# A transformer layer with routed experts: scatters, shared chunks, row weights and tile lists rearranged

## The edit

The group 2 scatters are issued ahead of all rows back. Five shared chunks instead of three run ahead of the expert tiles. A scattered row grows from 129 to 130 words: the new word is the token's weight for that choice, with which ScalarE scales the expert's result as it evacuates it; VectorE then adds whole chunks unweighted. The tile list of group 0 is built in iteration 14 instead of 16, that of group 1 after the last iteration, and the row weights are computed earlier. The fetched expert results lie in two parts of KZ with room for all eight chunks, so no fetch waits for a combine. The tails are cleared after 16 loads instead of 33. The diff:

```diff
@@ -32,14 +32,14 @@
 SLOT0 = tuple(sum(SLOTS[:g]) for g in range(NG))
 SLX = max(SLOTS)
 NTILES = sum(SLOTS)
-W = D + 1
+W = D + 2
 NOWHERE = 1 << 20
 T = NT * P
 REGION = T + P
 ZROWS = SLOTS[NG - 1] * P
 XROWS = ZROWS + NE * REGION
 RING = 16
-SH1 = 3
+SH1 = 5
 CH = 512
 NCH = NB * S // CH
 CT = CH // P
@@ -124,6 +124,7 @@
         kz = KZ[:, :, :, :, :].rearrange("p n g j t -> p n (g j t)").bitcast(F32)
         XS = kz[:, 1, 0:RING * W].rearrange("p (n d) -> p n d", n=RING)
         YS = PR[:, :, :, :].rearrange("p n a t -> p (n a t)")[:, 0:RING * D].rearrange("p (n d) -> p n d", n=RING)
+        Y = [kz[:, n, :].rearrange("p (t k d) -> p t k d", t=NT // 2, k=2) for n in (0, 2)]
         XS_ID = XS.bitcast(mybir.dt.uint32)
         XN2_ID = XN2[:, :, :].bitcast(mybir.dt.int32)
         XT = tok[:, 0:3 * P].rearrange("p (n t) -> p n t", n=3)
@@ -133,8 +134,6 @@
         TSIL = vx_flat[:, 0:2 * F].rearrange("p (n f) -> p n f", n=2)
         THID = vx_flat[:, 2 * CH:2 * CH + 3 * F].rearrange("p (n f) -> p n f", n=3)
         WB = [vx_flat[:, at:at + 2 * F] for at in (2 * CH + 3 * F, 2 * CH + 5 * F, 2 * F)]
-        NY = NT // 2
-        Y = PR[:, :, :, :].rearrange("p n a t -> p (n a t)").rearrange("p (t k d) -> p t k d", t=NY, k=2)
         up_flat = up_raw[:, :, :].rearrange("p e f -> p (e f)")
         dn_flat = dn_raw[:, :, :, :].rearrange("p e v d -> p (e v d)")
 
@@ -203,7 +202,7 @@
         ge_ok = sem("ge_ok")
 
         zeros_ok = sem("zeros_ok")
-        zero_st = sem("zero_st"); id_ok = sem("id_ok"); back_ok = sem("back_ok")
+        zero_st = sem("zero_st"); mark_ok = sem("mark_ok"); back_ok = sem("back_ok")
         rt = sem("rt")
         sel_ok = sem("sel_ok"); rm_ok = sem("rm_ok"); rv_ok = sem("rv_ok")
         slot_ok = sem("slot_ok"); list_ok = sem("list_ok"); tail_ok = sem("tail_ok"); tail_st = sem("tail_st")
@@ -342,31 +341,25 @@
                 sp.wait_ge(qk_ok[g], 16 * STACKS * NB)
             sp.wait_ge(sb_ok, NB * H)
             for i in range(NTILES):
-                if i == SLOT0[NG - 1] - 12:
+                if i == RING:
                     clear_tails()
                 load(i)
 
             def fetch(c):
 
-                if c == 0:
-                    sp.wait_ge(pv_ok, NB * G)
-                    for n in range(RING):
-                        sp.wait_ge(ys_st[n], 16 * len(range(n, NTILES, RING)))
-                if c * CT >= NY:
-                    sp.wait_ge(cb_ok, 2 * (c - NY // CT) + 2)
-                at = c * CT % NY
-                sp.dma_start(Y[:, at:at + CT, :, :], ys_v[:, c * CT:(c + 1) * CT, :, :]).then_inc(y_ld[c], 16)
+                h, at = divmod(c * CT, NT // 2)
+                sp.dma_start(Y[h][:, at:at + CT, :, :], ys_v[:, c * CT:(c + 1) * CT, :, :]).then_inc(y_ld[c], 16)
 
             def store(c):
                 sp.wait_ge(cb_ok, 2 * c + 2)
                 sp.dma_start(out_v[:, c * CT:(c + 1) * CT, :], X[:, c * CT:(c + 1) * CT, :]).then_inc(out_ok, 16)
 
-            for c in range(NY // CT):
+            for n in range(RING):
+                sp.wait_ge(ys_st[n], 16 * len(range(n, NTILES, RING)))
+            for c in range(NCH):
                 fetch(c)
             for c in range(NCH):
                 store(c)
-                if c + NY // CT < NCH:
-                    fetch(c + NY // CT)
             sp.wait_ge(out_ok, 16 * NCH)
 
         @block.gpsimd
@@ -396,7 +389,6 @@
             def scatter(g, k, lo, hi):
 
                 if lo == 0 and k == 0:
-                    pool.wait_ge(slot_ok, g + 1)
                     pool.wait_ge(xn2_ok, sum(GB[:g + 1]))
                     pool.wait_ge(zero_st, 16 * len(ZERO_PARTS))
                 for t in range(GT0[g] + lo, GT0[g] + hi):
@@ -405,12 +397,20 @@
                         out_offset=bass.IndirectOffsetOnAxis(ap=SLOT[:, t, k:k + 1].bitcast(mybir.dt.uint32), axis=0),
                     ).then_inc(sc_st[g][k], 16)
 
-            def second_ids(g):
+            def first_marks(g):
+
+                pool.wait_ge(slot_ok, g + 1)
+                rows = slice(GT0[g], GT0[g] + GT[g])
+                pool.tensor_scalar(XN2[:, rows, D + 1], GW[:, rows, 0], 1.0, None, ALU.mult).then_inc(mark_ok, 1)
+                pool.wait_ge(mark_ok, 2 * g + 1)
+
+            def second_marks(g):
 
                 pool.wait_ge(sc_st[g][0], 16 * GT[g])
                 lo, hi = GT0[g], GT0[g] + GT[g]
-                pool.tensor_scalar(XN2_ID[:, lo:hi, D], cst[:, C_ID + lo:C_ID + hi], 1.0, None, ALU.add).then_inc(id_ok, 1)
-                pool.wait_ge(id_ok, g + 1)
+                pool.tensor_scalar(XN2_ID[:, lo:hi, D], cst[:, C_ID + lo:C_ID + hi], 1.0, None, ALU.add)
+                pool.tensor_scalar(XN2[:, lo:hi, D + 1], GW[:, lo:hi, 1], 1.0, None, ALU.mult).then_inc(mark_ok, 1)
+                pool.wait_ge(mark_ok, 2 * g + 2)
 
             def rows_back(i):
 
@@ -477,13 +477,14 @@
                 if i == -2:
                     rotate(1)
                 if i == NB - 2:
+                    first_marks(0)
                     scatter(0, 0, 0, 13)
                 if i == NB - 1:
                     scatter(0, 0, 13, GT[0])
-                    second_ids(0)
+                    second_marks(0)
                     scatter(0, 1, 0, 5)
                 if i == NB:
-                    scatter(0, 1, 5, 10)
+                    scatter(0, 1, 5, 9)
                 if front:
                     for g in range(G):
                         pad_keys(f, pf, g)
@@ -494,20 +495,18 @@
                 if i == 0:
                     pool.memset(ZT[:, 0:D], 0.0)
                     pool.tensor_scalar(XN2_ID[:, :, D], cst[:, C_ID:C_ID + NT], 0.0, None, ALU.add)
-                    pool.memset(ZT[:, D:W].bitcast(mybir.dt.int32), NOWHERE).then_inc(zeros_ok, 1)
+                    pool.memset(ZT[:, D + 1:W], 0.0)
+                    pool.memset(ZT[:, D:D + 1].bitcast(mybir.dt.int32), NOWHERE).then_inc(zeros_ok, 1)
 
             run(iteration)
-            scatter(0, 1, 10, GT[0])
-            scatter(1, 0, 0, GT[1])
-            second_ids(1)
-            scatter(1, 1, 0, GT[1])
+            scatter(0, 1, 9, GT[0])
+            for g in range(1, NG):
+                first_marks(g)
+                scatter(g, 0, 0, GT[g])
+                second_marks(g)
+                scatter(g, 1, 0, GT[g])
             for i in range(NTILES):
                 rows_back(i)
-                if i % 2 and i // 2 < 2 * GT[2]:
-                    n = i // 2
-                    if n == GT[2]:
-                        second_ids(2)
-                    scatter(2, n // GT[2], n % GT[2], n % GT[2] + 1)
 
         @block.scalar
         def _(act):
@@ -666,7 +665,8 @@
                 if i >= RING:
                     act.wait_ge(ys_st[i % RING], 16 * (i // RING))
                 act.wait_ge(td_ok, i + 1)
-                act.activation(YS[:, i % RING, :], ps[:, TD + i % NTD, 0:D], ACT.Copy).then_inc(tde_ok, 1)
+                act.activation(YS[:, i % RING, :], ps[:, TD + i % NTD, 0:D], ACT.Identity,
+                               scale=XS[:, i % RING, D + 1:W]).then_inc(tde_ok, 1)
 
             for c in range(SH1):
                 shared(c)
@@ -991,12 +991,8 @@
                 if i == ROUTE_AT + 3:
                     route_sums(0, range(2, TURNS[0]))
                 if i == NB - 1:
-                    dve.wait_ge(lo_ok, NB)
-                    dve.wait_ge(hi_ok, NB)
                     route_top(1)
-                if i == NB:
-                    tiles_ready(0)
-                    tiles_from(0)
+                    route_weights(1)
                 reduce(2); reduce(3)
                 if front and not front_first:
                     rope_mul(0, q_ok, 0, rq_ok)
@@ -1010,7 +1006,13 @@
                     route_best(0, 1)
                 if i == ROUTE_AT + 3:
                     route_places(0)
+                if i == NB - 2:
+                    dve.wait_ge(lo_ok, NB)
+                    dve.wait_ge(hi_ok, NB)
+                    tiles_ready(0)
                 reduce(8); reduce(9)
+                if i == NB - 2:
+                    tiles_from(0)
                 reduce(10); reduce(11)
                 if tail:
                     normalise()
@@ -1021,9 +1023,8 @@
                     route_sums(1, range(TURNS[1]))
                     route_places(1)
                     route_slots(1)
-                if i == NB:
+                if i == NB - 2:
                     tile_experts(0)
-                    tile_rows(0)
                 if more:
                     dve.wait_ge(mv1, i + 4)
                 reduce(12)
@@ -1043,17 +1044,12 @@
                     norm_stats(X[:, tiles(i - 1), :], stat2, st2)
                 if i == ROUTE_AT + 2:
                     route_sums(0, range(2))
+                    route_weights(0)
                 if i == ROUTE_AT + 3:
                     route_slots(0)
                     route_next(0)
-                if i == NB:
-                    route_next(1)
```

(27 more changed lines are left out.)

## The program it belongs to

```python
x = x + attention(layernorm(x))            # 16 heads of 8, rotary embedding, softmax over 256 keys
h = layernorm(x).reshape(4096, 128)
gates = sigmoid(h @ Wg)                    # 8 experts
vals, idx = top_k(gates, 2); vals = vals / vals.sum(-1, keepdims=True)
shared = silu(h @ Ws1) * (h @ Ws3) @ Ws2   # 128 -> 256 -> 128
routed = sum over the two chosen e of  vals_e * (silu(h @ We1[e]) * (h @ We3[e]) @ We2[e])
x = x + (shared + routed) / 3
```

## Baseline

| what | value |
|---|---|
| time, median of 3 (lowest, highest) | 524.72 us (523.21, 525.4) |
| the profiled execution's own time | 526.05 us |
| its span | 524.2 us |
| mean granted TensorE clock | 0.947 |
| TensorE busy | 460.0 us (88%) |
| VectorE busy | 379.8 us (72%) |
| ScalarE busy | 289.4 us (55%) |
| GpSimd busy | 355.2 us (68%) |
| moved by DMA | 43.68 MB |

### Profiler output for the unedited kernel

The page is one execution under the profiler, slowest core; times in us unless marked ns, Lnnn a source line. Parts: engine busy times, 40 slices in busy tenths (PEclk is TensorE's granted clock), DMA queues, the critical chain, the costliest instruction groups (busy, mean ns, idle before and its releaser), DMA issues. The chain is left out here.

```text
span 524.2 us, 11876 instructions
## 1 busy us (share of the span) xinstructions
PE 460.0 (88%) x3529; PEld 357.6 (68%) x3529; DVE 379.8 (72%) x955; ACT 289.4 (55%) x696; POOL 355.2 (68%) x579
## 2 busy tenths in 40 slices
PE   4589999999999999998999997198998479999981
PEld 3346777777777777766777664057988379999551
DVE  5388787888878887999989865746675325665397
ACT  2115668767876777676677686132545235555210
POOL 4695887677678866876776777476777777677100
PEclk9659999999999999999999999689999969999996
DMA  5442255323322422232232111024232333321555
GB/s 156 110 92 49 44 125 115 65 61 89 79 54 68 98 62 69 68 91 51 59 69 54 36 56 40 25 66 103 67 90 82 102 107 108 97 83 47 177 168 152
DMA packets 50830, 43.68 MB, mean 83 GB/s; under 512 B 7776, under 2 KB 46688, under 8 KB 50768
## 3 DMA queue, kind: packets, MB, share of 16 engines
q1 hardware_dynamic: 46448, 34.04, 26.9%
q0 software_dynamic: 4320, 8.89, 5.0%
HBM read 15.52 MB, written 13.22 MB: 55 GB/s over the span
## 5 line engine op out<-in xcount | busy, mean ns | idle before, releaser
L895 DVE TENSOR_REDUCE MX<-ps 128x2 f32<-128x512 f32 x256 | 169.1, 686 | 39.4 <-PE ps L1209 37.0
L550 ACT ACTIVATE PR<-ps 128x512 f32<-128x512 f32 x256 | 147.7, 601 | 63.1 <-PE ps L1227 61.2
L1209 PE MATMUL ps<-KZ,QK 96*128 96x512 f32 x256 | 119.3, 472 | 11.2 <-DVE MX L895 6.1
L1227 PE MATMUL ps<-QK,KZ 128*128 128x256 f32 x512 | 113.4, 305 | 0.2 <-ACT PR L550 0.2
L1227 PEld LDWEIGHTS ps<-QK,KZ 128*128 128x128 f32 x512 | 90.1, 190 | 29.5 <-issue 18.1
L455 POOL TENSOR_SCALAR KZ<-QK,cst 128x256 fp32r<-128x256 f32 x192 | 88.7, 477 | 0.0
L1469 PE MATMUL ps<-tok,VX 128*128 128x128 f32 x568 | 77.2, 280 | 2.3 <-DVE VX L1112 2.3
L403 POOL DMA_INDIRECT xs<-XN,SLOT x64 | 63.4, 990 | 19.4 <-issue 18.3
L1178 PE MATMUL ps<-PR,VX 128*32 128x256 f32 x1024 | 74.1, 385 | 0.9 <-ACT PR L550 0.9
L1469 PEld LDWEIGHTS ps<-tok,VX 128*128 128x128 f32 x568 | 70.7, 196 | 3.3 <-DVE VX L1112 3.2
L1209 PEld LDWEIGHTS ps<-KZ,QK 96*128 96x128 f32 x256 | 50.4, 197 | 29.2 <-DVE MX L895 17.7
(11 more groups left out here) (149 smaller groups left out, 667.6 us busy)
## 6 DMA issues: line engine op xcount, KB each, us to landing
QK<-HL SPq DMA_DIRECT2D x192, 64.0 KB, 2.1
KZ<-xs SPq DMA_DIRECT2D x71, 64.5 KB, 1.9
PR<-ys SPq DMA_DIRECT2D x8, 512.0 KB, 5.0
up_raw<-in_w_up SPq DMA_DIRECT2D x9, 256.0 KB, 2.9
out<-X SPq DMA_DIRECT2D x8, 256.0 KB, 2.4
QK<-QK SPq DMA_DIRECT2D x16, 96.0 KB, 2.2
xs<-ZT SPq DMA_DIRECT2D x3, 451.5 KB, 5.1
dn_raw<-in_w_down SPq DMA_DIRECT2D x9, 128.0 KB, 2.7
```

The source lines that it names most:

```text
L550: act.activation(PR[:, h % 8, :, :], ps[:, SB + (pb + h) % 3, :].rearrange("p (a t) -> p a t", a=TT), ACT.Exp, scale=SCALE).then_inc(ex_ok, 1)
L895: dve.tensor_reduce(MX[:, qt, 2 * hp:2 * hp + 2], ps[:, SA + u % 2, :].rearrange("p (h k) -> p h k", h=2), op=ALU.max, axis=AX.X).then_inc ...
L1209: mm(ps[:, SA + u % 2, :], QK[0:KA, pa, 0, g, qt * P:(qt + 1) * P], KZ[0:KA, pa, g, j:j + 2, :], start=True, stop=True).then_inc(sa_ok, 1)
L1227: last = mm(ps[:, SB + (pb + h) % 3, kt * S:(kt + 1) * S], KZ[:, pb, g, j, kt * P:(kt + 1) * P], QK[:, pb, 0, g, :], start=True, stop=True)
```

## Forecast, written ahead of the run

Three stretches matter: last normalisation, expert tiles, combine. Tiles end near 481, three shared chunks run to 497, combining at 8 x 1.4 us gives 509, plus a 2.4 us store: 512. Predicted 512.5 us, range 505 to 520.

## Measured

Change in run time: -2.4%.

The changed kernel takes 512.39 us (median of 4 runs, 510.59 to 514.35) against 524.37 us before (4 runs): ratio 0.9757, 95% interval 0.973 to 0.9784. The profiled execution took 514.35 us, the slowest of the four, with a span of 512.5 us.

What follows compares the result with a forecast made beforehand.

Steps and rivals of the forecast that it cites:

- The last normalisation: Before the feed-forward: with tile lists moved, the mean runs about 7.5 us earlier; net gain about 5 us.
- the list inside attention: Group 0's tile list, some 6 us of VectorE, now inside an attention iteration: charged 2 to 3 us.
- GpSimd's remaining scatters: After the last normalisation: they start at about 335 us instead of 339.92.
- The expert tiles: 39 scatters at 1.27 us put first row back near 390 to 392; tiles end near 481, against 484.17.
- the new wait: Expert tiles, tile 16: TensorE waits for the first row back and stalls some 7 us.
- 8.50 us stall behind group 2: Expert tiles before the change: TensorE's stall of 8.50 us, said to be replaced by some 7 us at tile 16.
- Five chunks ahead: Five shared chunks of 5.2 us put the first tile near 368; three remain at the end, 481 to 497.
- The combine: Kernel's end: two whole-chunk adds, about 1.4 us a chunk instead of 4.65; eight chunks end at 509, fetches hidden.
- The other side: GpSimd no earlier, attention loses 6 us, rows back near 400, ring holds TensorE until 492: 525 us; slower 0.04.

## Review

### Why the prediction was right in its time and wrong in one of its causes

The change brings 12.0 us (524.37 to 512.39 us; 512.5 was forecast). The main cause is two of its smaller parts. Both were measured in the old order, that is with three shared chunks ahead of the tiles and group 2's scatters between the rows back. Clearing the tails (eight transfers of empty rows by SyncE) after 16 loads instead of 33 brings 7.1 to 7.6 us: putting only that back raised a kernel from 515.30 to 522.93 us, and TensorE's wait of 9.02 us came back with it. Applying the row weights on ScalarE brings 6.7 us: putting them on VectorE raised 508.61 to 515.30 us. The earlier lists and row weights, with the wider row and the room for all chunks, bring 2.8 us: with them alone a kernel took 522.93 us, against 525.75 for the kernel before on the same chip. Issuing all scatters ahead takes back 3.0 us: with group 2's scatters put back between the rows, the changed kernel took 509.34 us.

**The last normalisation** (forecast: TensorE gets there 7.5 us earlier, less 2 to 3 us for the list inside attention). The first shared chunk started 6.65 us earlier, so the list inside attention cost about 1 us and not 2 to 3, and GpSimd's remaining scatters began at 333.26 us, not at 335. How much of the 6.65 us arrives at the end depends on what follows. Putting the lists back in the changed kernel cost 5.7 us, for there GpSimd's scatters set when rows go back (first at 394.7 us in place of 390.13). In the old order, with late clears, the lists moved the first shared chunk by 6.2 us (336.6 against 342.75), the first row back by 4.0 (371.4 against 375.4) and the clears by only 2.7 (408.22 against 410.93), and the span by 2.6.

**The expert tiles** (forecast: the first row back at 390 to 392 us, a wait of some 7 us for the ring, tiles ending near 481). Measured: 390.13, 8.00 and 481.56. The failed step is the cause given for the old wait: the prediction said that the new wait replaces an "8.50 us stall behind group 2", that is behind that group's scatters. The wait was for SyncE, which issued eight clears in 8.57 us between two loads. The clears' new place did not appear in the sum at all. In the chain of waits of the kernel before, a row transfer lands at about 408 us, the last of the 33 loads are issued, and only then, at 410.93 us, come the clears, which stand behind them in program order. The Trainium skill, "DMA: Bandwidth & Descriptors", section "Anatomy of one DMA — SWDGE (gpsimd) path", says of DMA engines in general that they do not wait on semaphores, and that the issuing sequencer does so before dispatch. The trace agrees: the clears do not overtake the loads that wait for a ring slot, and the next load, at 420.33 us, does not overtake the clears. The two waits are therefore not one thing that moves. The old one goes with the clears, the new one comes with the scatters, and with the clears early and the scatters between the rows neither is there (longest wait for a load 1.0 us with five chunks ahead).

That the tile stage came out in time has two reasons. The first row back was worked out from GpSimd's 1.27 us a transfer, which still sets it in the changed kernel; the 39 scatters ahead of it and their waits took 56.9 us there. Behind the wait TensorE sets the pace, as forecast: from 405.00 to 476.01 us it takes up a tile every 1.45 us, and it is busy all of the time from 430 to 480. The forecast's own terms do not quite give its times: five chunks of 5.2 us from a start at about 338 us (342.75 less 5) put the first tile near 364 and not 368 (measured: 363.5), and from 368 on, 71 tiles of 1.45 us and a wait of 7 us end at 478, not at 481. The two slips pull in opposite directions. In the run the first five tiles behind the wait took 9.95 us in place of 7.25, at the lower clock at first (granted clock 0.50 from 395 to 397 us), and the last tile ended 5.5 us after it was taken up.

**Five chunks ahead.** The forecast has three chunks at the end, 481 to 497 us, and so it was (last residual at 497.62). But the chunks ahead earn nothing by themselves: with the scatters between the rows, three ahead took 508.61 us and five 509.34. With all scatters ahead they fill a wait, which grew from 8.00 to 16.7 us with three ahead, and that kernel took 519.60 us. The five chunks and the scatters ahead are one choice, and together they lose 3 to 4 us (512.39 against 508.61).

**The combine** (forecast: from 4.65 us to about 1.4 us a chunk, 8 x 1.4 us from 497 on, a store, 512). Eight chunks took 11.58 us from 498.23, and the span ended at 512.5 us. The old figure was mis-sized: 4.65 us covered two chunks, 2.33 us each. The end did not rest on it, but what the part is worth does: 7.2 us over eight chunks and not 26. With the weights back on VectorE the changed kernel took 521.18 us, 8.8 us more. In the old order most of the combining runs between the last shared chunks: with three chunks ahead and the scatters between the rows only 2.86 us of it were left behind the last residual. The fetches did not begin at 481 but at 488.85 us, when the last row had gone back, and the last of them, issued at 494.6, landed after the combine had begun; no gap in it came from that.

The sum itself is short: 497 plus 11.2 plus 2.4 is 510.6 us, not 512. The combine began 1.2 us later than forecast, took 0.4 us longer, and 2.7 us followed it. And 512 is a time of the trace, whose span is 1.9 us shorter than the time of the same execution (512.5 and 514.35 us), for which nothing was added. That the forecast of 512.5 us lies 0.1 us from the median is in part luck.

ScalarE pays for the weights: its eviction of 128 x 128 rose from 277 to 367 ns (medians), while TensorE stayed busy all of the time from 430 to 480 us, as before. The Trainium skill, "ScalarE: Activation LUTs", section "What ACT_TABLE_LOAD costs", gives about 93 ns for each per-partition pointer operand; the trace agrees, with 90 ns, though the edit also changes the function from Copy to Identity.

**The other side** (forecast: 525 us if GpSimd starts no earlier and attention loses 6 us). That did not happen: the remaining scatters went on from 333.26 us and not from 339.92, and the first row went back at 390.13.

What stays open: room for all fetched chunks and the wider row were not tried by themselves, and the earlier lists were measured together with them. The late clears were put back only in the old order, with the row weights on VectorE; what their place is worth with all scatters ahead, where SyncE has no load to issue from 363 to 393 us, was not measured.

### What to carry to other kernels

Ask which queue a wait stands in before asking which data it waits for: here eight clears that nobody needed yet held back the next load for 8.6 us, so put such work where the queue waits anyway. Moving work ahead of a stage is only worth the wait that it fills; check that another part of the same change has not made that wait. When a row of a profile carries a count, divide by it before using it as the cost of one.

### What the runs showed of the hardware

The eight clears, whose rows come from a register, took 8.57 us of SyncE's queue, about 1.07 us each, though each moves only 128 rows. The sixteen loads ahead of them in the changed kernel, which take their rows in the same way, took 17.40 us, 1.09 us each.

A wait of 8 to 9 us had a second price. The granted clock over 400 to 430 us was 0.83 with it and 1.00 without. TensorE, at full clock before it, fell to its lower level, 1.2 GHz (granted clock 0.50 from 419.60 to 423.00 us), for the first tiles after it: the up-projection of a tile took 1.92 us against 1.06 us just before the wait.

A VectorE add of 128 x 512 from SBUF alone took 692 ns, the same as one with a PSUM operand (691 ns), and a scalar_tensor_tensor of that size in the shared chunks took 688 ns. In the combine, four weighted row-tile operations take 1.17 us (64 in 18.76 us) and one whole-chunk add 0.72 us (16 in 11.58 us). So it is probably the number of instructions that makes the difference, and not the kind of operation; a weighted add of a whole chunk was not run.
